# Projection stage of a vision-text block: the last 64 channels of keys and values of a batch as one 128-column weight group

**Profile.** How to read it: one execution, slowest core, us unless ns; L and a number is a source line. 1 busy time by engine, 2 the same in 40 slices (tenths; PEclk the granted TensorE clock), 3 DMA queues, 4 the chain that set the end, 5 groups by cost and what they waited for, 6 DMA issues and landing times.

```text
span 547.0 us, 6842 instructions
## 1 busy us (share of the span) xinstructions
PE 439.3 (80%) x2427; PEld 326.9 (60%) x2435; DVE 432.0 (79%) x849; ACT 229.9 (42%) x333; POOL 257.2 (47%) x258
## 2 busy tenths in 40 slices
PE   5899997577777777787748965989989989998943
PEld 5654445455555556666634834858677867676822
DVE  5777947989989989987648656879998989898753
ACT  0256653433333333322043234455645464645623
POOL 2232513855666665562402253446564656565141
PEclk9999998788788888878878977999998999999966
DMA  8600000000000000000030000000000000000000
GB/s 333 175 0 1 1 2 1 0 0 2 0 0 1 1 0 0 0 1 0 0 153 0 2 0 2 29 8 2 29 2 30 1 30 2 30 0 30 1 30 29
DMA packets 10609, 12.66 MB, mean 23 GB/s; under 512 B 720, under 2 KB 9296, under 8 KB 10576
## 3 DMA queue, kind: packets, MB, share of 16 engines
q1 hardware_dynamic: 9712, 9.77, 5.3%
q10 hardware_dynamic: 864, 2.47, 1.1%
HBM read 8.99 MB, written 3.24 MB: 22 GB/s over the span
## 4 chain that ended last, share of the span: by engine, by line
PE 52%; DVE 26%; issue 9%; ACT 5%; POOL 5%; DMA 1%; ACTq 0%; POOLq 0%; DVEq 0%
PE psum L1127 13%; PE psum L1191 11%; PE psum L1265 7%; PE psum L1182 6%; DVE arena L768 5%; PE psum L1183 5%; DVE arena L794 3%; DVE arena L849 2%; DVE z L590 2%; PE psum L1121 2%; DVE psum L703 2%; DVE k_all L706 1%; ACT z L1012 1%; ACT z L1010 1%; DVE z L704 1%
## 5 line engine op out<-in xcount | busy, mean ns | idle before, releaser
L1265 PE MATMUL psum<-vf_w,arena 128*128 128x192 f32 x396 | 72.8, 335 | 12.3 <-DVE arena L773 9.8
L1265 PEld LDWEIGHTS psum<-vf_w,arena 128*128 128x128 f32 x396 | 65.8, 194 | 15.7 <-DVE arena L773 11.1
L1182 PE MATMUL psum<-k_all,id 128*128 128x272 f32 (+1 forms) x96 | 42.9, 540 | 40.0 <-DVE k_all L706 36.1
L1191 PE MATMUL psum<-arena,id 128*128 128x272 f32 (+1 forms) x240 | 61.9, 408 | 9.0 <-POOL arena L431 5.6
L1191 PEld LDWEIGHTS psum<-arena,id 128*128 128x128 f32 x240 | 48.3, 202 | 18.9 <-DVE arena L698 9.7
L419 POOL TENSOR_TENSOR arena<-arena 128x1056 f32<-128x1056 f32 x12 | 23.4, 1946 | 67.6 <-DVE psum L663 67.6
L1182 PEld LDWEIGHTS psum<-k_all,id 128*128 128x128 f32 x96 | 24.9, 272 | 49.3 <-issue 44.0
L1049 ACT ACTIVATE arena<-psum,col,scale 128x512 f32<-128x512 f32 (+1 forms) x54 | 36.2, 745 | 37.8 <-PE psum L1294 37.2
L1038 ACT ACTIVATE arena<-psum,bias 128x512 f32<-128x512 f32 (+1 forms) x54 | 34.9, 651 | 32.8 <-PE psum L1127 32.8
L768 DVE TENSOR_TENSOR arena<-arena 128x512 f32<-128x512 f32 (+1 forms) x36 | 39.2, 1126 | 2.5 <-ACT arena L1038 2.5
L1003 ACT ACTIVATE psum<-psum 128x1056 f32<-128x1056 f32 x12 | 12.4, 1035 | 66.1 <-PE psum L1183 66.1
(11 more groups left out here) (176 smaller groups left out, 1081.3 us busy)
## 6 DMA issues: line engine op xcount, KB each, us to landing
hid<-txt SPq DMA_DIRECT2D x8, 384.0 KB, 3.7
out<-hid SPq DMA_DIRECT2D x8, 384.0 KB, 2.6
arena<-kf_src ACTq DMA_DIRECT2D x1, 768.0 KB, 7.1
arena<-w SPq DMA_DIRECT2D x1, 768.0 KB, 6.0
arena<-rows SPq DMA_DIRECT2D x1, 672.0 KB, 4.5
arena<-attn_w ACTq DMA_DIRECT2D x1, 576.0 KB, 4.7
vf_w<-vf_src ACTq DMA_DIRECT2D x1, 576.0 KB, 9.5
arena<-tok_w SPq DMA_DIRECT2D x1, 576.0 KB, 11.3
```

Source lines behind the costliest of these rows:

```text
L1182: pe.matmul(gain[par][:, cols], id32[:], slot(k_all, j)[:, at:at + n], start=True, stop=False)
L1191: mm = pe.matmul(gain[par][:, cols], id32[:], part, start=i == 0, stop=i == 2)
L1265: pe.matmul(ps[:, 0:C], kf[:, g, cols], vf_w[:, g], start=g == 0, stop=g == G - 1)
```

**Starting point.**

| | before |
|---|---|
| time, median of 3 runs | 547.63 us (546.30 to 548.46) |
| time of the profiled execution | 548.77 us |
| span of its profile | 547.0 us |
| TensorE matmuls busy | 439.3 us (80%) |
| VectorE busy | 432.0 us (79%) |
| ScalarE busy | 229.9 us (42%) |
| GpSimd busy | 257.2 us (47%) |
| granted TensorE clock, mean | 0.903 |

**Reference program.**

```python
def _L0_attn_ref(x, ln1_w, ln1_b, ...):
    h = _ln(x, ln1_w, ln1_b)
    k = h @ Wk_a.T                       # (8, 528, 192) @ (192, 192)
    v = h @ Wv_a.T
    sr = jax.nn.sigmoid(h @ Wr_a.T)
    y = bi_wkv(decay / Tn, first / Tn, k, v)
    x = x + sr * y @ Wo_a.T
    ...
h = concatenate([dct_tokens(x), txt])
h = h + _L0_attn_ref(_layernorm(h), ...)
h = h + _L0_ffn_ref(_layernorm(h), ...)
```

**Change tried.** The weights hold the last 64 columns of k and of v side by side. One group of five matmuls with 128 weight columns now gives both for one batch: k on partitions 0 to 63, v on 64 to 127. Even batches write it to bank 5 and odd ones to bank 6. The group of r keeps its 64 columns. As k and v of a batch now lie above each other and the two batches of a pair in different banks, the readout of a pair's shared slot takes two instructions of 64 partitions for k (ScalarE) and two for v (VectorE) in the place of one of 128 each, and one of each two reads one half of the partitions and writes the other half. The image round keeps its 64-column groups; its waits on k, v and r now all stand ahead of its first group.

```diff
@@ VectorE, projection_round
                 if pair is not None:
-                    dve.wait_ge(vb_done, pair + 1)
-                    V.tensor_scalar(v_all[:, bass.ds(pair + B, 1), IMG:T].rearrange("p a t -> p (a t)"), bank[6][:],
-                                    1 / WSCALE, bias[:, 4:5], ALU.mult, ALU.add).then_inc(v_stored, 1)
+                    dve.wait_ge(kvb_done, pair * 2 + 2)
+                    for half in (0, CB):
+                        V.tensor_scalar(slot(v_all, pair + B)[half:half + CB, IMG:T], bank[6 if half else 5][CB:P],
+                                        1 / WSCALE, bias[CB:P, 4:5], ALU.mult, ALU.add).then_inc(v_stored, 1)
@@ ScalarE, projection_round
                 if pair is not None:
-                    hold(act, kb_done, pair + 1)
-                    store(slot(k_all, pair + B)[:, IMG:T], bank[5][:], ACT.Identity, 3, k_stored)
+                    act.wait_ge(kvb_done, pair * 2 + 2)
+                    for half in (0, CB):
+                        store(slot(k_all, pair + B)[half:half + CB, IMG:T], bank[6 if half else 5][0:CB], ACT.Identity, 3, k_stored)
                     hold(act, projected, pair * 2 + 2)
                     store(slot(r_all, pair + B)[:, IMG:T], bank[7][:], ACT.Tanh, 13, r_stored)
@@ TensorE, projection_round
-                    for j, (stored, done) in enumerate(((k_stored, kb_done), (v_stored, vb_done), (r_stored, projected))):
-                        wcols = slice(GB + j * CB, GB + (j + 1) * CB)
-                        if now.image:
-                            pe.wait_ge(stored, 3 * PAIRS)
-                            ...
-                        else:
-                            if not now.par:
-                                at_least(pe, stored, p * 3)
-                            if now.n == 0 and j == 2:
-                                pe.wait_ge(img_copied, 1)
-                                pe.wait_ge(bias_copied, 2)
-                            mm = group(bank[5 + j][now.half:now.half + CB], kvr_w, wcols, zt, slice(0, now.nw))
-                            if now.par or j == 2:
-                                mm.then_inc(done, 1)
+                    wcols = [slice(GB + j * CB, GB + (j + 1) * CB) for j in range(3)]
+                    if now.image:
+                        pe.wait_ge(k_stored, 4 * PAIRS)
+                        pe.wait_ge(v_stored, 4 * PAIRS)
+                        pe.wait_ge(r_stored, 3 * PAIRS)
+                        for j, done in enumerate((kb_done, vb_done, projected)):
+                            group(bank[5 + j][0:CB, 0:64], kvr_w, wcols[j], zt, slice(0, 64))
+                            group(bank[5 + j][CB:P, 0:64], kvr_w, wcols[j], zt, slice(64, 128)).then_inc(done, 1)
+                    else:
+                        if now.par == 0 and p:
+                            pe.wait_ge(k_stored, p * 4)
+                            pe.wait_ge(v_stored, p * 4)
+                            pe.wait_ge(r_stored, p * 3)
+                        group(bank[5 + now.par], kvr_w, slice(GB, GB + 2 * CB), zt, slice(0, now.nw)).then_inc(kvb_done, 1)
+                        if now.n == 0:
+                            pe.wait_ge(img_copied, 1)
+                            pe.wait_ge(bias_copied, 2)
+                        group(bank[7][now.half:now.half + CB], kvr_w, wcols[2], zt, slice(0, now.nw)).then_inc(projected, 1)
```

More of the change, by code:

```diff
@@ L211, in fusion_kernel @@
         inv_spread, inv_copied = sem("inv_spread"), sem("inv_copied")
-        ka_done, va_done, ra_done, kb_done, vb_done, projected = (
-            sem(n) for n in ("ka_done", "va_done", "ra_done", "kb_done", "vb_done", "projected"))
+        ka_done, va_done, ra_done, kb_done, vb_done, kvb_done, projected = (
+            sem(n) for n in ("ka_done", "va_done", "ra_done", "kb_done", "vb_done", "kvb_done", "projected"))
         k_stored, v_stored, r_stored = sem("k_stored"), sem("v_stored"), sem("r_stored")
@@ L437, in wkv_round @@
                 own(j, par)
-            pool.wait_ge(k_stored, 2 + B + PAIRS)
-            pool.wait_ge(v_stored, 2 + B + PAIRS)
+            pool.wait_ge(k_stored, 2 + 2 * B)
+            pool.wait_ge(v_stored, 2 + 2 * B)
             arguments(0, 0)
@@ L627, in projection_round @@
                         V.tensor_scalar(img_slots(v_all), img_cols(bank[3][:, 0:P]), 1 / WSCALE, bias[:, 1:2], ALU.mult, ALU.add).then_inc(v_stored, 1)
-                        dve.wait_ge(vb_done, PAIRS + 1)
+                        dve.wait_ge(vb_done, 1)
                         V.tensor_scalar(img_b(v_all), bank[6][:, 0:64].rearrange("p (g t) -> p g t", g=PAIRS),
@@ L640, in _ @@
             dve.wait_ge(mlp_split, 4)
-            dve.wait_ge(k_stored, 2 + B + PAIRS)
+            dve.wait_ge(k_stored, 2 + 2 * B)
             dve.wait_ge(r_stored, 2 + B + PAIRS)
-            dve.wait_ge(v_stored, 2 + B + PAIRS)
+            dve.wait_ge(v_stored, 2 + 2 * B)
             for buf, val in ((env[0], NEG), (env[1], NEG), (sbk[0], 0.0), (sbk[1], 0.0), (gain[0], 0.0), (gain[1], 0.0)):
@@ L940, in store @@
                 scale = 1 / WSCALE if func == ACT.Identity else 0.5 / WSCALE
-                A.activation(dst, src, func, bias=bias[:, column:column + 1], scale=scale).then_inc(semaphore, 1)
+                A.activation(dst, src, func, bias=bias[0:src.shape[0], column:column + 1], scale=scale).then_inc(semaphore, 1)
             def split_mlp_weights(i):
@@ L983, in projection_round @@
                 if now and now.image:
-                    act.wait_ge(kb_done, PAIRS + 1)
+                    act.wait_ge(kb_done, 1)
                     store(img_b(k_all), bank[5][:, 0:64].rearrange("p (g t) -> p g t", g=PAIRS), ACT.Identity, 3, k_stored)
@@ L1021, in wkv_round @@
                     gains(j + 1, 1 - par)
-            act.wait_ge(k_stored, 2 + B + PAIRS)
+            act.wait_ge(k_stored, 2 + 2 * B)
             act.wait_ge(projected, 1 + B)
@@ L1130, in project_a @@
             def project_a(s, j, stored, done):
+                of_pair = 3 if j == 2 else 4
                 if s.image:
-                    pe.wait_ge(stored, 3 * PAIRS - 1)
+                    pe.wait_ge(stored, of_pair * (PAIRS - 1) + 2)
                 elif s.par:
-                    pe.wait_ge(stored, s.pair * 3 + 1)
-                elif not (isinstance(s.pair, int) and s.pair == 0):
-                    pe.wait_ge(stored, s.pair * 3 - 1)
+                    pe.wait_ge(stored, s.pair * of_pair + 1)
+                elif s.pair:
+                    pe.wait_ge(stored, (s.pair - 1) * of_pair + 2)
                 group(bank[2 + j][:, 0:s.nw], kvr_w, slice(j * CA, (j + 1) * CA), proj_z16[s.par], slice(0, s.nw)).then_inc(done, 1)
@@ L1155, in projection_round @@
                     zt, p = proj_z16[now.par], now.pair
-                    for j, (stored, done) in enumerate(((k_stored, kb_done), (v_stored, vb_done), (r_stored, projected))):
-                        wcols = slice(GB + j * CB, GB + (j + 1) * CB)
-                        if now.image:
-                            pe.wait_ge(stored, 3 * PAIRS)
-                            group(bank[5 + j][0:CB, 0:64], kvr_w, wcols, zt, slice(0, 64))
-                            group(bank[5 + j][CB:P, 0:64], kvr_w, wcols, zt, slice(64, 128)).then_inc(done, 1)
-                        else:
-                            if not now.par:
-                                at_least(pe, stored, p * 3)
-                            if now.n == 0 and j == 2:
-                                pe.wait_ge(img_copied, 1)
-                                pe.wait_ge(bias_copied, 2)
-                            mm = group(bank[5 + j][now.half:now.half + CB], kvr_w, wcols, zt, slice(0, now.nw))
-                            if now.par or j == 2:
-                                mm.then_inc(done, 1)
+                    wcols = [slice(GB + j * CB, GB + (j + 1) * CB) for j in range(3)]
[16 more added lines that the diff above has]
+                        group(bank[7][now.half:now.half + CB], kvr_w, wcols[2], zt, slice(0, now.nw)).then_inc(projected, 1)
             projection_schedule(projection_round)
@@ L1223, in _ @@
             pe.wait_ge(edges_ready, 14)
-            pe.wait_ge(k_stored, 2 + B + PAIRS)
-            pe.wait_ge(v_stored, 2 + B + PAIRS)
+            pe.wait_ge(k_stored, 2 + 2 * B)
+            pe.wait_ge(v_stored, 2 + 2 * B)
             pe.wait_ge(r_stored, 2 + B + PAIRS)
```

**Outcome.** New time over old: 0.989, so faster.

The changed kernel takes 542.07 us (median of 6 runs, 540.82 to 543.05) against 548.05 us of the kernel before (6 runs, 546.30 to 549.39): ratio 0.989, 95% interval 0.9864 to 0.9915, so it is faster by about 6.0 us. The profiled executions took 548.77 us (span 547.0) before and 541.54 us (span 539.4) after.

The account below looks back on a forecast made before the run. The prediction took TensorE to bound the projection: 8.9 us of matmuls less 1.8 us of waits and 0.2 us at the end gave 6.9, taken as 6.6 for later clock shifts; 541.0 us, 8 times in 10 between 538.5 and 544.6.

Parts of the forecast that it names:

- TensorE is the pace: In the projection TensorE ends last, without waits; 40 matmuls taken at 0.223 us each give 8.9 us, all on the chain.
- VectorE is tight at this pace: In the projection, 18.8 us of VectorE work fills three rounds of 6.25 us; transposes wait about 1.8 us for its low half.
- One of these waits stands in the round after VectorE's slow x1 copies: After the x1 copy of 3.90 us, the next batch's turn waits for VectorE's low half; waits counted: 0.3, 0.6, 0.9 us.
- The readouts ahead of the low half make waits: Mostly in even rounds, two VectorE readouts ahead of the low half delay the next batch; part of about 1.8 us.
- ScalarE has room, at 7 of 11 us: In the projection, ScalarE, busy 7 of 11 us, has room for one added readout of about 0.69 us per pair.
- 64 partitions cost what 128 do: Each added readout of 64 partitions was assumed to cost a full one: 0.75 us on VectorE, about 0.69 us on ScalarE.
- The end of the stage costs 0.2 us: At the projection's end, a second k readout precedes the last r readout and gives back 0.2 us.
- The strongest way to the other side: VectorE and ScalarE set the pace, only last rounds gain, later clock gives back 3 us: 549 us; slower 0.02, within 0.5% 0.08.

**Why the prediction was right, and which term was too small.**

The prediction said 541.0 us (538.5 to 544.6), faster; measured were 542.07 us against 548.05, ratio 0.989. The main cause of the gain is the 40 matmuls that are gone, five in each of 8 rounds. With the group of five matmuls for the last 64 channels of r issued twice in each round, which puts 40 matmuls back and leaves the wide group and the split readouts as changed, the kernel took as long as before (ratio 1.0001). "The stage" below is the projection from its first matmul to the first scan: 63.31 us before, 58.10 after, and 63.32 with the r group twice. The steps of the prediction:

- **TensorE is the pace, and a matmul costs the same with 64 or 128 weight columns, so 40 taken matmuls give 8.9 us.** Right in kind, slightly large: a round without waits fell from 7.37 to 6.29 us, 1.08 us for a group of five, 8.64 us in all. The 0.223 us for one matmul in the prediction spread over all 30 some 0.2 us of a round that stays: 30 matmuls took 6.70 us, 25 take 5.62. The Trainium skill, "TensorE: Matmul & The Clock Gate", Part 1, gives 215.7 ns from start to start of 512-column matmuls at the full clock; the trace agrees, with 1.08 / 5 = 0.216 us.
- **VectorE is tight at this pace, and the transposes will wait for its low half (the float16 remainder of the next batch's activations), 1.8 us in all.** Right in kind and too small: 3.20 us. This is the term that was mis-sized. The prediction counted 0.3, 0.6 and 0.9 us; the trace has 0.27, 0.88, 0.23 and 1.82 in the second, third, fifth and sixth round.
- **One of these waits stands in the round after VectorE's slow x1 copies.** Right, and here lies most of the 1.4 us that the prediction missed: its largest count was 0.9 us, and this wait was 1.82. The x1 copies (four instructions that write normalised activations to a tile) ran in the fifth round beside GpSimd's subtractions for the MLP weights and took 3.90 us in the place of 1.25. The kernel before shows the same 3.90 us, where rounds of 7.37 us absorbed it. With the subtractions held back, the 1.82 us wait was gone and the stage fell from 58.10 to 56.30 us. In the stage that one collision takes back a fifth of the 8.64 us.
- **The readouts ahead of the low half make waits.** Only half right. With the two v readouts behind the low half the 0.88 us of the third round went, but the wait of the sixth grew by 1.2 us; with GpSimd out of the way too, a wait of 0.75 us came up there and the stage gained only 0.19 us (56.30 to 56.11). VectorE idled for ScalarE's high half where the readouts had stood. The rest of the loss, 1.2 to 1.4 us, is so not one instruction's place. 0.27 us of it goes back to VectorE idling until 30.11 us for TensorE's matmuls of the image tokens. For what remains, VectorE's whole work in its fixed order, together with ScalarE, is the likely cause; no run takes work away from VectorE to show it.
- **ScalarE has room, at 7 of 11 us.** Too easy: it was busy 9.01 of 11 us between 43 and 54 us, and the chain that ended last ran through it from 42.78 to 46.45 us.
- **64 partitions cost what 128 do.** Right: 756 ns against 751 for a v readout. The pair of them costs a little more than two such steps: they start at 39.24 and 40.03 us and the next instruction at 40.81, 0.79 and 0.78 us each, where the single readout before was followed after 0.67 us. The Trainium skill, "VectorE: DVE Perf Modes", section "Two Vector instructions with no wait between them", gives as a model that an instruction starts only when all earlier ones have finished if an input or its output starts in another group of 32 partitions than the last one in the same memory did. The trace agrees: the second readout, whose output starts at partition 64 where the first one's starts at 0, begins 0.03 us behind the end of the first, and instructions of like place start before the end.
- **The end of the stage costs 0.2 us, since a second k readout precedes the last r readout.** Right in size: from the image round's first matmul to the first scan it took 2.91 us before (84.94 to 87.85) and 3.09 us after (79.05 to 82.14). The second k readout costs this only at the shorter pace: with the r group twice it was there as well, and the same stretch took 2.92 us (83.62 to 86.54).
- **The strongest way to the other side**, VectorE and ScalarE as the pace of all rounds and a slower clock later, did not come: three of the seven later rounds ran without a wait, and the mean granted clock was 0.903 before and 0.902 after.

The sum for the stage is 63.31 - 8.64 + 3.20 + 0.18 = 58.05 us, and the profile has 58.10. So the stage gained 5.2 us, where the prediction had 6.9 and took 6.6 for the whole kernel. That the whole time came as near as it did, 6.0 us, is in part luck. The two profiled executions differ by 7.2 us, and the 2.0 us that are not of the stage are 0.50 at the start, 1.28 in the scans, 0.61 in the MLP, and 0.37 the other way after the span.

The scans are not touched by the change, and their length goes with how long TensorE was busy with the same matmuls in them: 188.27 us with 137.35 us busy in the changed kernel, 189.55 with 138.33 in the kernel before. But with only the readouts split, and no gain in the stage, they took 188.20 us with 137.26 busy, and with the subtractions late 190.01 with 139.28. The start moves between 23.2 and 24.5 us over seven profiled executions. So this part is scatter as far as these runs tell. It is also why the profile of the kernel with late subtractions is no shorter than that of the changed one: the scans were 1.74 us longer and the stage 1.80 shorter. The mean granted clock was 0.899 in all four runs with the subtractions late and 0.902 in all six of the changed kernel. Whether moving the stage's end brings that lower clock with it stays open.

**What to carry to other kernels.**

In this kernel a matmul group that uses half of the weight columns cost as much as a full one: two such groups over the same activations are worth one whole group when merged, if the readouts that get more numerous have room. Before summing such a gain, divide the busy time of the next engine by the new length of a round. VectorE had 18.8 us of work for three rounds (2.65 us of it the x1 copies held up by GpSimd), 85% of the old pace and 100% of the new one, before the added readouts. Then collisions that the old pace had hidden lie on the path: the 2.65 us beside GpSimd cost 1.8 us of the stage. Moving the readouts in VectorE's order gave 0.19 us of the stage at best, taking the collision away gave 1.8 us. Neither showed in the whole time beyond its interval.

**What the runs showed of the hardware that was not expected.**

- VectorE and ScalarE read 64 partitions of PSUM and write them to the other half of SBUF's partitions at the price of a straight readout: on VectorE all eight took 755 to 757 ns, four of which change halves, and on ScalarE the eight k readouts, four of which change halves, took 679 ns on average, against 0.69 us for one of 128 partitions.
- GpSimd's subtraction held up not only VectorE's copy with one SBUF input (1.71 us in the place of about 0.37) but also, with the readouts split in the kernel before, a subtraction with two (1.87 us in the place of 0.42), while a v readout from PSUM beside it kept its 0.75 us (at 73.86 us, beside subtractions from 71.53 to 74.84 us, in the kernel with late subtractions).
- TensorE's clock can fall within this stage. In one execution of the kernel with the v readouts behind the low half TensorE idled 0.40 and then 2.28 us, between 59 and 64 us, and the granted clock was 0.78 and 0.54 of full speed from 60 to 65 and from 65 to 70 us, that is partly at 1.2 in the place of 2.4 GHz; the fifteen matmuls behind the transposes took 5.84 us instead of 3.52. A wait of 1.82 us alone, in the changed kernel, left it at 1.00.
